# Graph layer and mixture of experts on one core: the adds of the expert outputs move from VectorE to GpSimd, with a new table of positions

## The chip, the cores and the metric

The kernel runs on one core of a Trainium2 chip. The metric is the device time of one execution in microseconds, the median of several runs. A core has five engines with queues of their own: TensorE (PE, matmuls into PSUM), VectorE (DVE), ScalarE (ACT), GpSimd (POOL) and SyncE (SP, which here starts the loads). They meet only at semaphores.

## The reference

`x` is 10000 x 128, `adj` 10000 x 10000, all float32. Two blocks with residuals:

```python
h = item_feat @ W_item.T + b_item
x = x + relu(adj @ h + layernorm(x) @ W_user.T + b_user)

xf = layernorm(x)
probs = softmax(xf @ gate_w + gate_b)              # 8 experts
cw = probs where among the top 2, else 0
for e in range(8):
    y = gelu(xf @ W1[e] + b1[e]) @ W2[e] + b2[e]   # 128 -> 256 -> 128
    out = out + cw[:, e:e+1] * y
x = x + out
```

## The kernel before

**Tiling.** The 10000 rows are cut into 20 blocks of T = 500. A block's sum over the 10000 columns of `adj` is made in 40 positions (NPOS): 39 of 256 columns each and a rest. Pass i (0 to 19) makes block i's product `adj @ h` in the PSUM bank `acc`, and in the same 40 positions the engines do the second layer (tail and experts) of the blocks before. A block's second layer takes two passes: positions 0 to 39 of the pass after its product, and 40 to 79, which are positions 0 to 39 of the pass after that (`p + NPOS`). Pass 0 also makes `h`; after pass 19 a last stretch without loads finishes the second layer of the last two blocks. Passes 2 to 19 are one loop body (`Fori`).

**Precision.** Each float32 product is made of three faster ones: a value is split into a high part (`hi`, a copy by ScalarE into the type fp32r) and a low part (`lo` = value - hi, by VectorE), and TensorE multiplies hi·hi, lo·hi and hi·lo. So for each position ScalarE makes `a_hi` from `raw` (L432, 128x1000), VectorE makes `a_lo` (L574), and TensorE does six matmuls (L784 to L786, two column tiles of three). `raw` and `a_lo` have 8 buffers, `a_hi` has 4.

**What orders the work.** Each engine walks through the positions in its own queue, and does at position p first its part of the product (`split_hi`, `split_lo`, `adj_step`) and then what the table of positions at the top of the file gives it there. A queue is strictly in order: what waits holds all that is behind it. Two waits tie the engines: `split_hi(i, p)` waits until TensorE has finished position p - 4 (`adj_used`), and `adj_step(i, p)` waits for `lo_ready` of p.

**The second layer of a block.** ScalarE takes the Relu out of `acc` at A_RELU (L456), VectorE adds `x` (x1_sb, L620, V_X1), TensorE transposes (T_TURN), VectorE takes mean and variance (V_STATS), GpSimd takes the power -0.5 (`tail(i)`, L394, a 125x4 operation "pow"), VectorE normalises (V_NORM), TensorE transposes back (T_BACK) into `ps_x`. ScalarE makes `xn_hi` (A_NORM, L460), VectorE `xn_lo` (V_LO, L629), ScalarE `xn_sb` (A_XN, L463). TensorE makes the gate's logits (T_GATE), VectorE, ScalarE (A_EXP, L466, which needs another activation table than the gelu) and VectorE (V_LOGITS, V_PROB, V_COMPARE, V_RANK, V_WEIGHT; L636 to L674) the weights. They are turned (T_TRANS), stored to memory (A_SPREAD, A_SEND) and read back spread over all partitions (`spread_sb`, S_SPREAD). Expert e: up step (L853 to L855, 6 matmuls into `ps_z`, at STARTS[e]), gelu (L484, two of 128x500) at STARTS[e] + A_FFN, `g_hi` (L490) at + A_SCALED, `g_lo` (L683) at + V_SCALED, down step (L813 to L815, 6 matmuls into `ps_y`) at DOWNS[e], scale (L692, `t_sb`, two buffers) at SCALES[e], add into `o_sb` (L706) at ADDS[e]; at the end ScalarE starts the store (A_STORE, L495). `xn_hi` may only be overwritten when all up steps of the block before are done:

```python
                if p == A_NORM:
                    act.wait_ge(t_back, i)
                    since(act, z_done, (i - 1) * (E * HH))
```

The same normalising is done for the first layer of the next block (`user`: V_USTATS, GpSimd's `user(i)` at L390, V_UNORM, U_TURN, A_USER, U_DENSE). GpSimd does nothing in the passes but `tail(i)` and `user(i)`.

Of the kernel before, what the change touches and what calls it, by code (L numbers as in the profile page):

```python
# [27 lines left out]
E = 8  # L28
# [3 lines left out]
NB = N // T  # L32
# [6 lines left out]
NPOS = NC + 1  # L39
# [34 lines left out]
def groups_split_at(p):  # L74

    return groups_at(0) if p == 0 else groups_at(p - HLAG) if p > HLAG else ()


T_TURN, T_BACK, T_GATE, T_TRANS = 1, 9, 13, 24
U_TURN, U_DENSE = 30, 38  # L80


STARTS = (15, 21, 24, 30, 37, 39, 43, 49)
DOWNS = (21, 28, 35, 38, 43, 45, 51, 55)
SCALES = (34, 37, 40, 42, 48, 51, 55, 61)
ADDS = (36, 40, 41, 42, 51, 54, 58, 62)

LAST_SCALES = (37, 38, 42, 43, 47, 52, 57, 61)
LAST_ADDS = (38, 42, 43, 44, 52, 57, 61, 61)
SPREADS = 4  # L90
S_SPREAD = (34, 34, 34, 35, 42, 45, 49, 54)
W_SPLIT = 16

A_RELU, A_NORM, A_XN, A_EXP, A_SPREAD, A_SEND, A_STORE, A_USER, A_FFN, A_SCALED = 2, 13, 15, 17, 27, 28, 30, 38, 4, 6
V_X1, V_STATS, V_NORM, V_LO, V_USTATS, V_UNORM, V_SCALED = 2, 4, 6, 12, 10, 31, 6
V_LOGITS, V_PROB, V_COMPARE, V_RANK, V_WEIGHT = 15, 18, 20, 22, 24


def since(engine, semaphore, count):

    if not isinstance(count, int) or count > 0:
        engine.wait_ge(semaphore, count)


def build(nc, adj_main, adj_rem, xT, xR, itemT, item_rem, w_itemT, b_item, w_userT, b_user, gate_w,
# [3 lines left out]
    ALU = mybir.AluOpType  # L109
# [3 lines left out]
    with ExitStack() as ctx:  # L113
        def sb(name, shape, dt=fp32):
            return ctx.enter_context(nc.sbuf_tensor(name, shape, dt))
# [4 lines left out]
        def sem(name):  # L120
            return ctx.enter_context(nc.semaphore(name))
# [28 lines left out]
        x1_sb = sb("x1_sb", [P, T])  # L150
        o_sb = sb("o_sb", [P, T])
# [36 lines left out]
        t_sb = [sb(f"t_sb{s}", [P, T]) for s in range(2)]  # L188
# [47 lines left out]
        x1_ready = sem("x1_ready")  # L236
# [73 lines left out]
        def _(sp):  # L310
# [68 lines left out]
        @block.gpsimd  # L379
        def _(pool):  # L380
            nc.gpsimd.memset(power_sb[:, :], -0.5).then_inc(power_ready, 1)
            for dst, src in consts:
                pool.dma_start(dst[:, :], src).then_inc(const_landed, 16)
            for landed, at, width in w1_pieces:
                pool.dma_start(landed[:, 0:width], w1[:, at:at + width]).then_inc(const_landed, 16)
            pool.wait_ge(power_ready, 1)

            def user(i):
                pool.wait_ge(u_var, i + 1)
                nc.gpsimd.tensor_tensor(rstd_sb[0][:, :], var_sb[0][:, :], power_sb[:, :], ALU.pow).then_inc(u_rstd, 1)  # L390
# [11 lines left out]
            with pool.Fori(1, NB) as i:
                tail(i)
                user(i)
            tail(NB)
# [127 lines left out]
        def _(dve):  # L533
# [50 lines left out]
            def moments(n, rows, stats_done, moments_done, var_done, count):  # L584

                for q in range(Q):
                    last = nc.vector.bn_stats(stats_sb[n][:, q * 6:(q + 1) * 6], rows[:, q * D:(q + 1) * D])
                last.then_inc(stats_done, 1)

                dve.wait_ge(stats_done, count)  # L590
                nc.vector.memset(var_sb[n][:, :], 0.0).then_inc(var_clear, 1)
                for q in range(Q):
                    last = nc.vector.bn_aggr(mv_sb[n][:, q * 2:(q + 1) * 2], stats_sb[n][:, q * 6:(q + 1) * 6])
                last.then_inc(moments_done, 1)
                dve.wait_ge(moments_done, count)
                nc.vector.tensor_scalar(var_sb[n][:, :], quarters(mv_sb[n][:, :], 2)[:, :, 1], EPS, None,  # L596
                                        ALU.add).then_inc(var_done, 1)

            def normalise(n, out, rows, done):
                for q in range(Q):  # L600
                    last = nc.vector.tensor_scalar(out[:, q * D:(q + 1) * D], rows[:, q * D:(q + 1) * D],
                                                   mv_sb[n][:, 2 * q:2 * q + 1], rstd_sb[n][:, q:q + 1],
                                                   ALU.subtract, ALU.mult)
                last.then_inc(done, 1)

            def user(i, p):
                if p == V_USTATS:
# [69 lines left out]
            def experts(i, p):  # L677

                if p - V_SCALED in STARTS:
                    e = STARTS.index(p - V_SCALED)  # L680
                    for j in range(HH):
# [11 lines left out]
                                                   in1=spread_sb[e % SPREADS][:, :], op0=ALU.add,  # L693
                                                   op1=ALU.mult).then_inc(scaled, 1)

            def add(i, p):
                for e in range(E):
                    if p != adds_at(i)[e]:
                        continue
                    dve.wait_ge(scaled, expert(i, e) + 1)  # L700
                    if e == 0:
                        since(dve, stored, i * 16 - 16)
                        dve.wait_ge(x1_ready, i)
                    else:
                        dve.wait_ge(added, expert(i, e))
# [36 lines left out]
        def _(pe):
# [99 lines left out]
            def experts(i, p):  # L842

                if p in STARTS:
# [5 lines left out]
                    for j in range(HH):  # L850
# [89 lines left out]
```

## Time and profile before

| | us |
|---|---|
| median of 3 runs | 1627.57 (1627.29 to 1629.96) |
| profiled execution, its own time | 1627.57 |
| its span | 1625.8 |
| PE busy | 1600.5 (98%) |
| DVE busy | 1487.9 (92%) |
| ACT busy | 1265.7 (78%) |
| POOL busy | 86.1 (5%) |
| DMA, mean rate | 287 GB/s |

Times in rows are from the start of the span. A busy PE need not be a PE at its peak, since matmuls overlap and their ends are modelled: the start of the next one tells more. Each instruction row has its start, its time, its engine, the line of the kernel and what it writes and reads.

### The profile page before, as it was taken

To read this page: it belongs to the slowest core of one execution; us is meant where nothing else is said; L and a number is where in the kernel's file an instruction comes from. 1 tells how busy PE (TensorE), PEld (TensorE's weight loads), DVE (VectorE), ACT (ScalarE), POOL (GpSimd) and SP (SyncE) were. 2 spreads that over 40 slices of the span, in tenths; PEclk is the share of its full clock that TensorE was granted. 3 is DMA by queue.
4 is the path that set the end of the run, shared out by engine and by line. 5 is a ranking of instruction groups with operands and counts; after the bars stand their busy time and mean duration, and the time that the engine had idled before them with its cause. 6 is when DMAs were issued, how large, how long until landed. Compare 5 with 4: busy or idle time off the path is not lost.

```text
span 1625.8 us, 26954 instructions
## 1 busy us (share of the span) xinstructions
PE 1600.5 (98%) x7325; PEld 1323.4 (81%) x7325; DVE 1487.9 (92%) x2324; ACT 1265.7 (78%) x1637; POOL 86.1 (5%) x63
## 2 busy tenths in 40 slices
PE   7999999999999999999999999999999999999997
PEld 6878888888888888888888888888888888888875
DVE  6988999898999999999999899999998989898986
ACT  5777878777878787878787787878787878777865
POOL 2000000000000000000000000000000000000000
PEclk9999999999999999999999999999999999999998
DMA  9999888989898989898989898988989898889842
GB/s 358 345 326 308 280 307 283 305 270 315 270 314 268 315 267 315 270 313 276 316 282 303 283 301 291 291 291 290 301 279 312 275 308 281 306 274 309 275 155 64
DMA packets 148974, 467.05 MB, mean 287 GB/s; under 512 B 16837, under 2 KB 44518, under 8 KB 148954
## 3 DMA queue, kind: packets, MB, share of 16 engines
q1 hardware_dynamic: 144776, 459.00, 84.4%
q10 hardware_dynamic: 3346, 5.51, 0.9%
q0 software_dynamic: 832, 2.30, 0.4%
q8 instruction: 10, 0.16, 0.0%
q14 instruction: 10, 0.08, 0.0%
HBM read 461.30 MB, written 5.44 MB: 287 GB/s over the span
## 4 chain that ended last, share of the span: by engine, by line
issue 91%; PE 3%; POOL 2%; DMA 1%; DVE 1%; ACT 1%; POOLq 0%; ACTq 0%; DVEq 0%
POOL rstd_sb L394 2%; DMA raw<-in_adj_main 1%; PE acc L784 0%; PE acc L785 0%; ACT g_sb L484 0%; PE acc L786 0%; DVE g_lo L683 0%; DMA w_item_sb<-in_w_itemT 0%; ACT a_hi L432 0%; DVE a_lo L574 0%; DVE o_sb L706 0%; PE ps_v L755 0%; PE ps_y L813 0%; PE ps_z L855 0%; PE ps_z L853 0%
## 5 line engine op out<-in xcount | busy, mean ns | idle before, releaser
L432 ACT ACTIVATE a_hi<-raw 128x1000 fp32r<-128x1000 f32 (+1 forms) x800 | 811.1, 1027 | 241.9 <-PE acc L786 183.0
L574 DVE TENSOR_TENSOR a_lo<-raw,a_hi 128x1000 fp32r<-128x1000 f32 x780 | 913.6, 1194 | 71.3 <-ACT a_hi L432 69.9
L784 PE MATMUL acc<-a_hi,h_hi 128*128 128x500 f32 x1560 | 611.6, 392 | 5.3 <-DVE a_lo L574 4.4
L786 PE MATMUL acc<-a_hi,h_lo 128*128 128x500 f32 x1560 | 606.8, 389 | 0.0
L785 PE MATMUL acc<-a_lo,h_hi 128*128 128x500 f32 x1560 | 604.7, 388 | 0.0
L784 PEld LDWEIGHTS acc<-a_hi,h_hi 128*128 128x128 f32 x1560 | 293.3, 188 | 64.0 <-issue 6.8
L786 PEld LDWEIGHTS acc<-a_hi,h_lo 128*128 128x128 f32 x1560 | 293.3, 188 | 59.5
L785 PEld LDWEIGHTS acc<-a_lo,h_hi 128*128 128x128 f32 x1560 | 293.8, 188 | 57.9
L484 ACT ACTIVATE g_sb<-ps_z,b_sb 128x500 f32<-128x500 f32 x320 | 198.0, 670 | 37.2 <-PE ps_y L815 29.8
L683 DVE TENSOR_TENSOR g_lo<-g_sb,g_hi 128x500 fp32r<-128x500 f32 x320 | 201.9, 672 | 22.8 <-ACT g_hi L490 22.8
L490 ACT ACTIVATE g_hi<-g_sb 128x500 fp32r<-128x500 f32 x320 | 179.2, 611 | 0.0
L853 PE MATMUL ps_z<-xn_hi,w_hi 128*128 128x500 f32 x320 | 128.7, 402 | 1.0 <-ACT g_sb L484 0.9
L813 PE MATMUL ps_y<-g_hi,w_hi 128*128 128x500 f32 x312 | 122.0, 391 | 5.1 <-DVE g_lo L683 5.1
L855 PE MATMUL ps_z<-xn_hi,w_lo 128*128 128x500 f32 x320 | 125.6, 393 | 0.0
L854 PE MATMUL ps_z<-xn_lo,w_hi 128*128 128x500 f32 x320 | 124.8, 390 | 0.0
L815 PE MATMUL ps_y<-g_hi,w_lo 128*128 128x500 f32 x312 | 122.0, 391 | 0.0
L814 PE MATMUL ps_y<-g_lo,w_hi 128*128 128x500 f32 x312 | 121.9, 391 | 0.0
L692 DVE SCALAR_TENSOR_TENSOR t_sb<-ps_y,b_sb,spread_sb 128x500 f32<-128x500 f32 x156 | 114.0, 732 | 0.0
L394 POOL TENSOR_TENSOR rstd_sb<-var_sb,power_sb 125x4 f32<-125x4 f32 x20 | 37.8, 1889 | 1248.3 <-DVE var_sb L596 1248.3
L706 DVE TENSOR_TENSOR o_sb<-o_sb,t_sb 128x500 f32<-128x500 f32 x140 | 94.3, 673 | 1.2 <-issue 0.2
L813 PEld LDWEIGHTS ps_y<-g_hi,w_hi 128*128 128x128 f32 x312 | 58.8, 189 | 19.3 <-issue 7.6
L853 PEld LDWEIGHTS ps_z<-xn_hi,w_hi 128*128 128x128 f32 x320 | 60.5, 189 | 17.0 <-issue 4.4
(125 smaller groups left out, 926.7 us busy)
## 6 DMA issues: line engine op xcount, KB each, us to landing
raw<-in_adj_main SPq DMA_DIRECT2D x780, 500.0 KB, 5.2
spread_sb<-scales SPq DMA_DIRECT2D x160, 250.0 KB, 6.9
xr_sb<-in_xR SPq DMA_DIRECT2D x20, 250.0 KB
x_sb<-in_xT SPq DMA_DIRECT2D x20, 250.0 KB, 4.3
out<-o_sb ACTq DMA_DIRECT2D x20, 250.0 KB, 5.9
items<-in_itemT SPq DMA_DIRECT2D x13, 384.0 KB, 8.3
raw<-in_adj_rem SPq DMA_DIRECT2D x20, 156.2 KB, 5.6
g_sb<-in_w POOLq DMA_DIRECT2D x4, 250.0 KB, 6.7
```

The lines of the kernel that those rows point to most:

```text
L432: nc.scalar.activation(a_hi[q][0:rows, 0:cols], raw[s][0:rows, 0:cols], ACT.Copy).then_inc(hi_ready, 1)
L484: nc.scalar.activation(g_sb[e % 2][j][:, :], ps_z[j][:, 0:T], ACT.Gelu, bias=b1_sb[:, e * HH + j:e * HH + j + 1]).then_inc(gelu_ready, 1)
L490: nc.scalar.activation(g_hi[e % 2][j][:, :], g_sb[e % 2][j][:, :], ACT.Copy).then_inc(g_hi_ready, 1)
L574: nc.vector.tensor_tensor(low, whole, val(high), ALU.subtract).then_inc(lo_ready, 1)
L683: nc.vector.tensor_tensor(g_lo[e % 2][j][:, :], g_sb[e % 2][j][:, :], val(g_hi[e % 2][j][:, :]), ALU.subtract).then_inc(g_lo_ready, 1)
L784: nc.tensor.matmul(acc[:, 0:T], w_hi, m_hi, start=(k == 0), stop=False)
L785: nc.tensor.matmul(acc[:, 0:T], w_hi, m_lo, start=False, stop=False)
L786: last = nc.tensor.matmul(acc[:, 0:T], w_lo, m_hi, start=False, stop=False)
L813: nc.tensor.matmul(y, w2_hi[:, cols], hi, start=(j == 0), stop=False)
L853: nc.tensor.matmul(ps_z[j][:, 0:T], w1_hi[:, at:at + P], xn_hi[:, :], start=True, stop=False)
L854: nc.tensor.matmul(ps_z[j][:, 0:T], w1_hi[:, at:at + P], xn_lo[:, :], start=False, stop=False)
L855: nc.tensor.matmul(ps_z[j][:, 0:T], w1_lo[:, at:at + P], xn_hi[:, :], start=False, stop=True).then_inc(z_done, 1)
```

## The change

The add of each expert leaves VectorE's function and becomes part of GpSimd's, with the same waits and operands, as `nc.gpsimd.tensor_tensor`. GpSimd's queue now also walks the positions, with `tail(i)` at P_TAIL = 6, `user(i)` at P_USER = 14, and the adds at ADDS. The last block's table of adds (LAST_ADDS) is gone. The tables of positions are new for all engines.

```diff
-T_TURN, T_BACK, T_GATE, T_TRANS = 1, 9, 13, 24
-U_TURN, U_DENSE = 30, 38
-STARTS = (15, 21, 24, 30, 37, 39, 43, 49)
-DOWNS = (21, 28, 35, 38, 43, 45, 51, 55)
-SCALES = (34, 37, 40, 42, 48, 51, 55, 61)
-ADDS = (36, 40, 41, 42, 51, 54, 58, 62)
+T_TURN, T_BACK, T_GATE, T_TRANS = 2, 9, 14, 23
+U_TURN, U_DENSE = 35, 38
+STARTS = tuple(range(14, 14 + 5 * E, 5))
+DOWNS = tuple(p + 8 for p in STARTS)
+SCALES = (32, 34, 37, 40, 45, 50, 55, 60)
+ADDS = tuple(p + 1 for p in SCALES)
 
-LAST_SCALES = (37, 38, 42, 43, 47, 52, 57, 61)
-LAST_ADDS = (38, 42, 43, 44, 52, 57, 61, 61)
+LAST_SCALES = (37, 38, 42, 43, 47, 52, 57, 60)
-S_SPREAD = (34, 34, 34, 35, 42, 45, 49, 54)
+S_SPREAD = (34, 34, 34, 35, 40, 45, 49, 54)
 
-A_RELU, A_NORM, A_XN, A_EXP, A_SPREAD, A_SEND, A_STORE, A_USER, A_FFN, A_SCALED = 2, 13, 15, 17, 27, 28, 30, 38, 4, 6
-V_X1, V_STATS, V_NORM, V_LO, V_USTATS, V_UNORM, V_SCALED = 2, 4, 6, 12, 10, 31, 6
-V_LOGITS, V_PROB, V_COMPARE, V_RANK, V_WEIGHT = 15, 18, 20, 22, 24
+A_RELU, A_NORM, A_XN, A_EXP, A_SPREAD, A_SEND, A_STORE, A_USER, A_FFN, A_SCALED = 2, 11, 13, 17, 26, 27, 30, 38, 4, 6
+V_X1, V_STATS, V_NORM, V_LO, V_USTATS, V_UNORM, V_SCALED = 2, 5, 8, 12, 13, 34, 7
+V_LOGITS, V_PROB, V_COMPARE, V_RANK, V_WEIGHT = 16, 18, 20, 21, 22
+P_TAIL, P_USER = 6, 14
...
         @block.gpsimd
...
+            def add(i, p):
+                for e in range(E):
+                    if p != ADDS[e]:
+                        continue
+                    pool.wait_ge(scaled, expert(i, e) + 1)
+                    if e == 0:
+                        since(pool, stored, i * 16 - 16)
+                        pool.wait_ge(x1_ready, i)
+                    else:
+                        pool.wait_ge(added, expert(i, e))
+                    nc.gpsimd.tensor_tensor(o_sb[:, :], x1_sb[:, :] if e == 0 else o_sb[:, :], t_sb[e % 2][:, :],
+                                            ALU.add).then_inc(added, 1)
+
+            def one_pass(i, with_finish):
+                for p in range(NPOS):
+                    if p == P_TAIL:
+                        tail(i)
+                    if p == P_USER:
+                        user(i)
+                    if with_finish:
+                        add(i - 1, p + NPOS)
+                    add(i, p)
+
+            one_pass(1, False)
+            with pool.Fori(2, NB) as i:
+                one_pass(i, True)
...
         @block.vector
...
-            def add(i, p):
-                for e in range(E):
-                    if p != adds_at(i)[e]:
-                        continue
-                    dve.wait_ge(scaled, expert(i, e) + 1)
...
-                    nc.vector.tensor_tensor(o_sb[:, :], x1_sb[:, :] if e == 0 else o_sb[:, :], t_sb[e % 2][:, :],
-                                            ALU.add).then_inc(added, 1)
```

## Rows read from the trace of the kernel before

**Rows 1.** Waits from 238.8 to 1571 us: total, times, longest.

```profile
PEld acc L775 <- DVE a_lo L574: 0.9, 4, 0.2
```

**Rows 2.** Line 456, whole span, then from 787 to 867 us.

```profile
L456 ACT ACTIVATE r_sb<-acc,b_user_sb x20: 678/680/681, 89.5 to 1572.2; 128x500 f32<-128x500 f32 x20
...
L456 ACT ACTIVATE r_sb<-acc,b_user_sb x2: 680/680/680, 787.8 to 866.3; 128x500 f32<-128x500 f32 x2
```

**Rows 3.** Window of one pass: PE, PEld, DVE, ACT, POOL busy, PEclk, DMA share, GB/s.

```profile
787.90:866.35 78.45, 78.45 (x359) 64.98 (x358) 73.47 (x115) 62.48 (x81) 3.84 (x2) 1.00 0.89 297
```

**Rows 4.** Groups by form, DVE, whole span: busy, mean ns.

```profile
L706 DVE TENSOR_TENSOR o_sb<-o_sb,t_sb 128x500 f32<-128x500 f32 x140 | 94.3, 673 | 1.2 <-issue 0.2
```

**Rows 5.** Timeline of one pass, 790 to 812 us: start, duration, engine.

```profile
790.46 1.14 ACT L490 ACTIVATE g_hi<-g_sb 128x500 fp32r<-128x500 f32 x2
...
791.48 1.97 ACT L432 ACTIVATE a_hi<-raw 128x1000 fp32r<-128x1000 f32 x2
...
808.88 0.38 PE L784 MATMUL acc<-a_hi,h_hi 128*128 128x500 f32 x1
...
809.14 0.59 ACT L460 ACTIVATE xn_hi<-ps_x 128x500 fp32r<-128x500 f32 x1 [0.81 <-PE ps_z L855]
809.63 1.24 ACT L484 ACTIVATE g_sb<-ps_z,b_sb 128x500 f32<-128x500 f32 x2
810.75 2.09 ACT L432 ACTIVATE a_hi<-raw 128x1000 fp32r<-128x1000 f32 x2
...
810.25 1.19 DVE L574 TENSOR_TENSOR a_lo<-raw,a_hi 128x1000 fp32r<-128x1000 f32 x1
811.36 0.67 DVE L629 TENSOR_TENSOR xn_lo<-ps_x,xn_hi 128x500 fp32r<-128x500 f32 x1
...
811.60 0.40 PE L813 MATMUL ps_y<-g_hi,w_hi 128*128 128x500 f32 x1
```

**Rows 6.** Timeline of the gate's stretch, 815 to 831 us.

```profile
815.66 0.94 PE L832 MATMUL ps_g<-gate_w_sb,xn_sb 128*125 128x8 f32 x8
816.45 0.48 PE L784 MATMUL acc<-a_hi,h_hi 128*128 128x500 f32 x1
...
815.86 1.04 ACT L432 ACTIVATE a_hi<-raw 128x1000 fp32r<-128x1000 f32 x1 [0.30 <-PE acc L786]
816.92 1.28 ACT L466 ACT_TABLE_LOAD   x1
818.21 0.23 ACT L466 ACTIVATE exp_sb<-shift_sb 125x32 f32<-125x32 f32 x1
...
817.19 1.26 DVE L683 TENSOR_TENSOR g_lo<-g_sb,g_hi 128x500 fp32r<-128x500 f32 x2
818.37 0.73 DVE L692 SCALAR_TENSOR_TENSOR t_sb<-ps_y,b_sb,spread_sb 128x500 f32<-128x500 f32 x1
...
830.49 0.42 DVE L663 TENSOR_TENSOR xt_sb<-xt_sb,before_sb 125x256 f32<-125x256 f32 x1
```

**Rows 7.** Timeline of POOL and DVE around two pows.

```profile
795.53 1.20 DVE L574 TENSOR_TENSOR a_lo<-raw,a_hi 128x1000 fp32r<-128x1000 f32 x1
796.65 0.67 DVE L683 TENSOR_TENSOR g_lo<-g_sb,g_hi 128x500 fp32r<-128x500 f32 x1
...
795.68 1.92 POOL L394 TENSOR_TENSOR rstd_sb<-var_sb,power_sb 125x4 f32<-125x4 f32 x1 [64.15 <-DVE var_sb L596]
...
1577.44 0.67 DVE L683 TENSOR_TENSOR g_lo<-g_sb,g_hi 128x500 fp32r<-128x500 f32 x1
...
1577.61 1.37 POOL L394 TENSOR_TENSOR rstd_sb<-var_sb,power_sb 125x4 f32<-125x4 f32 x1 [61.75 <-DVE var_sb L596]
```

**Rows 8.** Timeline of PE after the last Relu.

```profile
1584.80 1.04 PE L832 MATMUL ps_g<-gate_w_sb,xn_sb 128*125 128x8 f32 x8 [0.99 <-ACT xn_sb L463]
...
1587.25 0.76 PE L813 MATMUL ps_y<-g_hi,w_hi 128*128 128x500 f32 x1 [1.41 <-DVE g_lo L683]
...
1589.89 0.62 PE L853 MATMUL ps_z<-xn_hi,w_hi 128*128 128x500 f32 x1
```

More of the change, by code:

```diff
@@ L289, in scales_at @@
             return LAST_SCALES if isinstance(i, int) and i == NB else SCALES
-        def adds_at(i):
-            return LAST_ADDS if isinstance(i, int) and i == NB else ADDS
         def pieces(width):
@@ L400, in _ @@
                 pool.dma_start(landed[:, 0:width], w2[:, at:at + width]).then_inc(w2_landed[n], 16)
[L402 to L405, printed above, removed]
+            def add(i, p):
[22 more added lines that the diff above has]
+                one_pass(i, True)
+            for p in range(NPOS):
+                if p == P_TAIL:
+                    tail(NB)
+                add(NB - 1, p + NPOS)
+                add(NB, p)
+            for p in range(NPOS, 2 * NPOS):
+                add(NB, p)
         @block.scalar
@@ L694, in experts @@
                                                    op1=ALU.mult).then_inc(scaled, 1)
-            def add(i, p):
-                for e in range(E):
-                    if p != adds_at(i)[e]:
-                        continue
-                    dve.wait_ge(scaled, expert(i, e) + 1)
[L701 to L705, printed above, removed]
-                    nc.vector.tensor_tensor(o_sb[:, :], x1_sb[:, :] if e == 0 else o_sb[:, :], t_sb[e % 2][:, :],
-                                            ALU.add).then_inc(added, 1)
             def one_pass(i, with_tail, with_finish):
@@ L719, in one_pass @@
                         experts(i - 1, p + NPOS)
-                        add(i - 1, p + NPOS)
                     if with_tail:
                         experts(i, p)
-                        add(i, p)
                     user(i, p)
@@ L732, in _ @@
                 experts(NB - 1, p + NPOS)
-                add(NB - 1, p + NPOS)
                 experts(NB, p)
-                add(NB, p)
             for p in range(NPOS, 2 * NPOS):
                 experts(NB, p)
-                add(NB, p)
         @block.tensor
```

## The prediction

> **What bounds the kernel now.** I read the waits of the 17 passes from the third Relu to the last first [rows 1], and look in them for one thing: does TensorE wait for another engine? Its matmuls have no line at all; a weight load has one, of 0.9 us in 1332 us. The other engines' waits are the slack of engines that run ahead. The starts of L456, one per pass, give the rhythm [rows 2]: 866.3 - 787.8 = 78.45 us, and 1572.2 - 89.5 = 1482.7 us = 70.6 us for pass 1 + 18 passes of 78.45. The window of one pass [rows 3] shows TensorE busy for 78.45 of 78.45 us at the full clock, VectorE for 73.47, ScalarE for 62.48, GpSimd for 3.84. TensorE bounds passes 2 to 19, and the change takes no matmul away. **In these 18 passes it can win nothing and only lose**: whenever a late a_lo makes TensorE wait, 18 passes pay. Outside them lies the tail after the last Relu, 1625.8 - 1572.2 = 53.6 us, where chains of engines set the time.
>
> **How orders turn into times.** TensorE needs 2.72 us for two positions (808.88 to 811.60 [rows 5], twelve matmuls), so 1.36 for a position, and 1.36 for each further group of six (an up step into ps_z, a down step into ps_y). ScalarE may split position p when TensorE has finished position p-4; VectorE follows, then TensorE wants that a_lo. An engine starts its next operation 0.08 to 0.11 before the last one ends (a_lo 810.25 lasts 1.19, the next starts at 811.36; two a_hi take 1.97, one 1.04). So the steps from start to start are: a_lo 1.11, xn_lo 0.59, xn_hi 0.49, xn_sb 0.5, gelu pair 1.12, g_hi pair 1.03, a_hi 0.93 [rows 5]; g_lo pair 1.18, t_sb (scale) 0.65, L663 and L667 together 0.8 with the wait between them, the two compares before them 0.7, gate matmuls 0.8, table load 1.28, exp 0.14 [rows 6]. A result is taken up 0.03 to 0.05 after it stands, TensorE's after 0.2.
>
> **The change, part by part.**
> *Adds.* 160 adds of 0.673 us [rows 4] leave VectorE; 8 x 0.59 (start to start) = 4.7 us of a pass. VectorE is off the path, so this is worth nothing in the 18 passes. They come to GpSimd, whose queue has room (3.84 busy). Its tail(i) and user(i) now stand between adds; each comes after an add whose scale VectorE issues earlier, so none of them is held for long.
>
> *The shared way into SBUF.* No row shows a 500-wide GpSimd add. But the two small pows tell something [rows 7]. At 795.68 a pow starts while an a_lo runs from 795.53 to 796.73; it takes 1.92 and ends at 797.60, 0.87 after the a_lo's end. At 1577.61 one starts beside a g_lo that ends at 1578.11 and takes only 1.37: it ends at 1578.98, again 0.87 after the VectorE operation. So GpSimd is held until VectorE's operation with two SBUF inputs is over. Does it hold VectorE in turn? The g_lo at 796.65 ran its normal 0.67 beside the rest of the pow, but a 4-wide pow has next to nothing to read. For an add I take that VectorE's next two-input operation waits while the add reads: bounds 0 (VectorE is never held), 0.67 (VectorE's own add; GpSimd not faster) and 0.67 + 0.87 = 1.54. I take h = 1.0, nearer to the row of the same shape. The Trainium skill (SBUF — State Buffer, Who interferes with whom) says that a VectorE instruction with two SBUF inputs and a GpSimd instruction that reads SBUF exclude each other, the later one fully blocked; the pow rows agree for GpSimd, and the g_lo at 796.65 doesn't show it for the whole instruction the other way. The Trainium skill (GPSIMD Engine Reference, Performance versus the Vector engine) has 4497 ns for a 2048-wide add, by proportion an estimate of 1.1 us; with it the sum below is 0.2 x 18 = 4 us higher.
>
> *xn_hi at position 11 instead of 13: wait A.* xn_hi (A_NORM) needs the last up step of the pass before (START 49, at position 9). In before it starts 809.14, 0.26 after TensorE leaves that step (808.88), and ScalarE had waited 0.81 for it [rows 5]; a_hi up to 13 was made already, so nobody cared. Now only a_hi up to 11 is. Count from Z = TensorE leaving that step: xn_hi Z+0.26, a_hi(12) Z+0.75 to 1.79, a_lo(12) Z+1.82 to 3.01. TensorE has positions 10 and 11 (the down step comes at 12, no longer at 11) and wants a_lo(12) at Z+2.72. **Wait A = 0.3 us.** I see no cover.
>
> *xn_sb at 13, ahead of the gelu of expert 7: wait B.* a_hi(13) ends Z+2.73; xn_lo is behind a_lo(12) on VectorE, 2.93 to 3.60; then xn_sb 3.63, gelu pair 4.13, a_hi(14) 5.25 to 6.29, a_lo(14) to 7.51. TensorE: position 12 from 3.01, down, position 13, ready for 14 at 3.01 + 3 x 1.36 = 7.09. **Wait B = 0.4 us.**
>
> *Gate block 14 to 22: wait C.* TensorE from 7.51: position 14, gate 0.8, up 0 (1.45: the matmul after a gate costs 0.09 more), positions 15 to 17, down 7, positions 18, 19, up 1, 20, 21: it wants a_lo(22) at Z+23.35. ScalarE from 6.19: a_hi(15) 0.94, g_hi pair 1.03, a_hi(16) 0.93, a_hi(17) 1.04, a table load 1.28, exp 0.14, a_hi(18) 1.04, the second load (for gelu) 1.28, gelu pair 1.12, a_hi(19) 1.04: a_lo(19) starts at 16.1. Then VectorE is full: a_lo 19, a_lo 20, compares 0.7, scale 7, a_lo 21, ranks 0.8, g_lo pair, a_lo 22. That is 4 x 1.11 + 0.7 + 0.65 + 0.8 + 1.18 + 0.08 = 7.85, end 23.95: 0.6 us late with no hold at all. In before the scale, the add and the ranks were spread over 21, 22 and 24. With holds: the add of expert 6 asks at 9.3, gets in after a_lo(16) at 10.4 and holds L640 (two SBUF inputs) to 11.4, which moves exp by 0.2; the add of expert 7 asks at 20.0, gets in at 21.0 and holds L663 until 22.0, 1.1 us. **Wait C = 0.6 + 0.2 + 1.1 = 1.9 us.** The other six adds fall where VectorE has something to spare (by the same count a_lo(7) ends 0.8 and a_lo(9) 1.3 before they are wanted, their holds counted), so I cost them at nothing; if that cover is gone, each costs up to 1.0.
>
> *The rest.* Up steps every 5 positions, down 8 later, g_lo one position later (V_SCALED 7): each down still comes a position after its g_lo; nothing. Spreads stay at 34, and scale 0 at 32 has some 3 us to spare after a landing of 7. T_TURN 2, V_STATS 5, V_NORM 8, U_TURN 35, V_UNORM 34 keep producer ahead of consumer; nothing. SP's queue is moved nowhere but one spread (42 to 40). Pass 0 and 1 have no older expert 5 to 7 in positions 0 to 22, so waits A to C don't arise there.
>
> *Tail.* Now down 7 of pass 19 starts only at 1587.25 after an idle of 1.41, a matmul taking 0.76 instead of the 0.38 of 808.88, and up 0 of pass 20 follows at 1589.89 [rows 8]. In the new order up 0 follows the gate matmuls (they start at 1584.80 now and take 1.04), and expert 7's down comes behind it: some 4 us earlier than 1589.89. The end loses little: two adds on VectorE after the last scale become one on GpSimd. Holds and the new order of gelus take some back: bounds -7 and 0, I take **-4 us**.
>
> **Sum.** 18 x (0.3 + 0.4 + 1.9 = 2.6) = 47; 1627.6 (the profiled execution, which is also the median; its span is 1625.8) + 47 - 4 = **1671 us**, 2.6% slower. Bounds with h: waits A + B + C are 1.3 at h = 0 and, with two holds on the path, 2.6 + 2 x 0.54 = 3.7 at h = 1.54.
>
> **Rivals.**
> 1. *VectorE is never held* (GpSimd takes what is left): A, B and 0.6 stay, 18 x 1.3 = 23: 1627.6 + 23 - 4 = 1647. For it: the g_lo at 796.65 ran on beside the pow. Against: a pow reads 4 columns.
> 2. *Longer holds*: h = 1.54, 18 x 3.7 = 67: 1691. VectorE would then be busy 73.5 - 4.7 + 8 x 1.54 = 81 us, more than the 78.45 of a pass, and would itself be the bound.
> 3. *The other side: the spare work hides A to C.* If a_hi(12) were not behind xn_hi in time, or TensorE came later to 12, 14 and 22 by other means, only the tail would count: 1627.6 - 4 = 1624, faster. It decides when the waits sum to less than 4/18 = 0.22 us a pass. For it: my counts of A and B are a few tenths, of the size of handovers that I read only to 0.05. Against: A alone is 0.3, and its chain has four links, each with a row.
>
> **Chances.** Forecast (1656 to 1682) 0.45; rival 2 and above 0.12; rival 1 with smaller waits, 1633 to 1656, 0.22; rival 3 with all that lies near it 0.21, of which 0.13 faster by over 0.2% (3.3 us, what this kernel's runs can tell from no change) and 0.08 within. Slower: 0.79. The range takes in both bounds of h and reaches into rival 3: 1628 to 1690.
>
> **What would show it.** TensorE gets a line in the waits of passes 2 to 19, for a_lo L574, 2 to 4 times a pass; Relu to Relu is 81 us, not 78.45; a_hi(12) starts 0.75 after TensorE leaves the last up step; GpSimd's adds take 1.1 to 2.2 us, by how long they are held; L663 or g_lo appears with over 1 us more than its usual time, once per add. If the rhythm stays 78.45, A is wrong; if a_lo, g_lo and L663 keep their durations, h is 0.

## The result, and the profile after

| | before | after |
|---|---|---|
| median, us | 1627.43 (1626.83 to 1629.96, 4 runs) | 1681.94 (1679.02 to 1683.05, 4 runs) |
| profiled execution | 1627.57 | 1680.87 |
| its span | 1625.8 | 1679.0 |

The changed kernel is slower: ratio 1.033, 95% interval 1.0311 to 1.0347. I had forecast 1671. The busy times of after on its page:

```profile
PE 1617.9 (96%) x7325; PEld 1314.1 (78%) x7325; DVE 1519.5 (90%) x2164; ACT 1257.2 (75%) x1637; POOL 386.2 (23%) x223
```

VectorE lost 160 adds of 0.67 us, 107 us in all, and is busy for 32 us *more* than before (1519.5, before 1487.9). So what is left on VectorE takes about 139 us longer.

**Where the 53 us lie.** The lines of after are numbered otherwise than those of before: the Relu L456 is now L482, a_lo L574 is L600, the adj matmuls L784 to L786 are L792 to L794, g_lo L683 is L709, the scale L692 is L718, the gate's L640 is L666 and L663 is L689, and the add is L409. The Relus (the tile `r_sb`) of after:

```profile
L482 ACT ACTIVATE r_sb<-acc,b_user_sb x20: 677/679/682, 90.1 to 1629.3; 128x500 f32<-128x500 f32 x20
```

I count pass 1 from the first Relu to the second, and passes 2 to 19 from the second to the last. The second Relu, first in after and then in before:

```profile
163.22 0.68 ACT L482 ACTIVATE r_sb<-acc,b_user_sb 128x500 f32<-128x500 f32 x1
```

```profile
160.37 0.68 ACT L456 ACTIVATE r_sb<-acc,b_user_sb 128x500 f32<-128x500 f32 x1 [1.39 <-PE acc L775]
```

Against [rows 2] and the spans this gives: up to the first Relu 90.1 (before 89.5), pass 1 73.1 (70.9), passes 2 to 19 (1629.3 - 163.2) / 18 = 81.45 each (78.44), tail 1679.0 - 1629.3 = 49.7 (53.6). The differences are 0.6 + 2.25 + 18 x 3.01 - 3.9 = 53.1, which but for rounding is the whole change in span (53.2). The passes carry it.

Window of one pass in after (columns as in [rows 3]):

```profile
819.40:900.60 81.20, 79.32 (x359) 64.67 (x358) 74.62 (x107) 61.98 (x81) 19.18 (x10) 1.00 0.85 283
```

The clock is full in the pass, as before; PE is busy for 79.32 of 81.20, where [rows 3] had no gap. The waits from 244 to 1625 us, the last 17 passes (us in total, times, longest), name what it waits for:

```profile
ACT xn_hi L486 <- PE ps_z L863: 77.7, 17, 4.9
PEld acc L792 <- DVE a_lo L600: 62.3, 78, 2.0
PE acc L792 <- DVE a_lo L600: 33.1, 55, 1.5
ACT xn_sb L489 <- DVE xn_lo L655: 15.8, 17, 0.9
```

[rows 1] had 0.9 us for a_lo; now a weight load has 62.3, and the matmuls have a line. The first and last row are the two ScalarE instructions that moved two positions forward: they wait up to 4.9 and 0.9 us, once per pass.

**The three stops of a pass.** Matmuls of one position start 0.227 us apart. I measure a stop as the distance of two starts beyond that. Everything is counted from Z, the moment at which TensorE leaves the last up step of the block before; in this pass Z = 835.92. Timeline of after around position 12 (here and below selected rows, PE's among them the last start before the stop and the first behind it):

```profile
835.92 0.39 PE L792 MATMUL acc<-a_hi,h_hi 128*128 128x500 f32 x1
836.17 0.59 ACT L486 ACTIVATE xn_hi<-ps_x 128x500 fp32r<-128x500 f32 x1 [4.32 <-PE ps_z L863]
836.66 1.96 ACT L458 ACTIVATE a_hi<-raw 128x1000 fp32r<-128x1000 f32 x2
837.72 1.20 DVE L600 TENSOR_TENSOR a_lo<-raw,a_hi 128x1000 fp32r<-128x1000 f32 x1 [1.81 <-ACT a_hi L458]
838.41 0.38 PE L794 MATMUL acc<-a_hi,h_lo 128*128 128x500 f32 x1
838.98 0.50 PE L792 MATMUL acc<-a_hi,h_hi 128*128 128x500 f32 x1 [0.19 <-DVE a_lo L600]
```

xn_hi starts at Z+0.25, a_hi(12) at Z+0.74, a_lo(12) at Z+1.80, and TensorE goes on at 838.98, 0.57 after its last start: **stop A is 0.34**. The matmul behind a stop lasts 0.50 instead of 0.39, and the next one starts 0.33 behind it instead of 0.227, so each stop costs 0.1 more than its length.

Around position 14, the same view:

```profile
839.54 0.59 ACT L489 ACTIVATE xn_sb<-ps_x 128x500 f32<-128x500 f32 x1 [0.93 <-DVE xn_lo L655]
840.03 1.24 ACT L510 ACTIVATE g_sb<-ps_z,b_sb 128x500 f32<-128x500 f32 x2
841.15 1.98 ACT L458 ACTIVATE a_hi<-raw 128x1000 fp32r<-128x1000 f32 x2
842.92 0.39 PE L794 MATMUL acc<-a_hi,h_lo 128*128 128x500 f32 x1
843.48 0.50 PE L792 MATMUL acc<-a_hi,h_hi 128*128 128x500 f32 x1 [0.18 <-DVE a_lo L600]
```

xn_sb waited 0.93 on ScalarE with the gelus and a_hi(14) behind it: **stop B is 0.33**. Around position 22:

```profile
855.73 1.19 DVE L600 TENSOR_TENSOR a_lo<-raw,a_hi 128x1000 fp32r<-128x1000 f32 x1
855.89 2.16 POOL L409 TENSOR_TENSOR o_sb<-o_sb,t_sb 128x500 f32<-128x500 f32 x1 [8.47 <-DVE t_sb L718]
856.84 1.50 DVE L689 TENSOR_TENSOR xt_sb<-xt_sb,before_sb 125x256 f32<-125x256 f32 x1
858.71 1.26 DVE L709 TENSOR_TENSOR g_lo<-g_sb,g_hi 128x500 fp32r<-128x500 f32 x2
859.23 0.39 PE L794 MATMUL acc<-a_hi,h_lo 128*128 128x500 f32 x1
859.89 1.19 DVE L600 TENSOR_TENSOR a_lo<-raw,a_hi 128x1000 fp32r<-128x1000 f32 x1
861.14 0.50 PE L792 MATMUL acc<-a_hi,h_hi 128*128 128x500 f32 x1 [1.51 <-DVE a_lo L600]
```

The add of expert 7 waits until the a_lo at 855.73 is over. Then L689, which has two inputs in SBUF too, stands still while the add reads: it takes 1.50. a_lo(22) ends at Z+25.16 (859.89 + 1.19 - 835.92), and **stop C is 1.68** (1.69 in the mean of the 18 passes). A + B + C = 2.36, with 0.1 behind each 2.66 of the 3.01 us.

**The hold, over the whole run.** Rows of after by tile (ns min/median/max):

```profile
L666 DVE TENSOR_TENSOR shift_sb<-logit_sb,top_sb x20: 191/816/825, 116.2 to 1642.8; 125x32 f32<-125x32 f32 x20
...
L689 DVE TENSOR_TENSOR xt_sb<-xt_sb,before_sb x20: 414/1493/1503, 125.2 to 1647.0; 125x256 f32<-125x256 f32 x20
...
L709 DVE TENSOR_TENSOR g_lo<-g_sb,g_hi x320: 659/670/1764, 126.0 to 1672.2; 128x500 fp32r<-128x500 f32 x160
...
L409 POOL TENSOR_TENSOR o_sb<-o_sb,t_sb x140: 1235/2142/3342, 149.9 to 1675.0; 128x500 f32<-128x500 f32 x140
```

L689 goes from 0.414 to 1.493: a hold of 1.08. g_lo's longest is 1.764, also 1.09 over its 0.67. The shortest add is 1.235 and the usual one 2.142: it waits for VectorE first, and then holds it.

**The remaining 0.35 of a pass.** In 11 of the 18 passes there is a further stop at position 7, where I had costed a hold at nothing. Pass 12 of after:

```profile
987.64 1.99 POOL L409 TENSOR_TENSOR o_sb<-o_sb,t_sb 128x500 f32<-128x500 f32 x1
988.41 2.33 DVE L709 TENSOR_TENSOR g_lo<-g_sb,g_hi 128x500 fp32r<-128x500 f32 x2
990.67 2.30 DVE L600 TENSOR_TENSOR a_lo<-raw,a_hi 128x1000 fp32r<-128x1000 f32 x2
991.14 0.39 PE L794 MATMUL acc<-a_hi,h_lo 128*128 128x500 f32 x1
991.91 0.50 PE L792 MATMUL acc<-a_hi,h_hi 128*128 128x500 f32 x1 [0.38 <-DVE a_lo L600]
```

The two g_lo take 2.33 instead of 1.26, and TensorE stops for 0.54 behind them. The mean over the 18 passes is 0.17, with the late start behind it 0.25. The last 0.1 belongs to the rest of the new table (e6 below).

**Pass 1.** Waits of after from 91 to 163.2 us:

```profile
PEld acc L792 <- DVE a_lo L600: 4.3, 7, 1.3
...
ACT xn_hi L486 <- PE ps_x L800: 2.5, 1, 2.5
```

Pass 1 has no up step of an older block, but xn_hi at position 11 waits 2.5 us here for the other thing it needs: `ps_x`, the end of the normalising chain, whose steps had moved back (V_STATS 4 to 5, V_NORM 6 to 8). a_hi(12) is behind it just the same.

### The profile page after: what moved, and what is told of

It is laid out like the page before. It is cut to its first block, busy times and chain, and to the rows that moved or that the text cites. A ratio compares the mean times of both kernels' runs of the same rounds, so it can differ in the third digit from the quotient of the medians.

```text
span 1679.0 us, 27094 instructions
## 1 busy us (share of the span) xinstructions
PE 1617.9 (96%) x7325; PEld 1314.1 (78%) x7325; DVE 1519.5 (90%) x2164; ACT 1257.2 (75%) x1637; POOL 386.2 (23%) x223
## 4 chain that ended last, share of the span: by engine, by line
PE 53%; DVE 21%; issue 14%; ACT 7%; DMA 3%; DVEq 1%; ACTq 0%; POOL 0%; POOLq 0%; SPq 0%
PE acc L792 12%; PE acc L794 11%; PE acc L793 11%; DVE a_lo L600 9%; ACT a_hi L458 4%; DVE g_lo L709 3%; ACT g_sb L510 3%; PE ps_y L821 2%; PE ps_z L863 2%; PE ps_y L822 2%; PE ps_y L823 2%; PE ps_z L861 2%; PE ps_z L862 2%; DVE t_sb L718 2%; DVE xt_sb L689 2%
## 5 line engine op out<-in xcount | busy, mean ns | idle before, releaser
L600 DVE TENSOR_TENSOR a_lo<-raw,a_hi 128x1000 fp32r<-128x1000 f32 x780 | 922.2, 1206 | 123.8 <-ACT a_hi L458 122.6
L792 PE MATMUL acc<-a_hi,h_hi 128*128 128x500 f32 x1560 | 618.4, 396 | 42.2 <-DVE a_lo L600 40.8
L794 PE MATMUL acc<-a_hi,h_lo 128*128 128x500 f32 x1560 | 606.8, 389 | 0.0
L409 POOL TENSOR_TENSOR o_sb<-o_sb,t_sb 128x500 f32<-128x500 f32 x140 | 293.7, 2098 | 535.5 <-DVE t_sb L718 535.1
L792 PEld LDWEIGHTS acc<-a_hi,h_hi 128*128 128x128 f32 x1560 | 293.3, 188 | 131.9 <-DVE a_lo L600 69.9
L794 PEld LDWEIGHTS acc<-a_hi,h_lo 128*128 128x128 f32 x1560 | 293.3, 188 | 60.2
L709 DVE TENSOR_TENSOR g_lo<-g_sb,g_hi 128x500 fp32r<-128x500 f32 x320 | 247.8, 814 | 4.0 <-ACT g_hi L516 3.9
L409 POOL TENSOR_TENSOR o_sb<-x_sb,t_sb 128x500 f32<-128x500 f32 x20 | 39.5, 1976 | 425.7 <-DVE t_sb L718 425.7
L718 DVE SCALAR_TENSOR_TENSOR t_sb<-ps_y,b_sb,spread_sb 128x500 f32<-128x500 f32 x156 | 114.0, 731 | 11.2 <-DMA spread_sb<-scales 8.6
L486 ACT ACTIVATE xn_hi<-ps_x 128x500 fp32r<-128x500 f32 x20 | 11.8, 589 | 88.0 <-PE ps_z L863 85.5
```

The costliest lines, as they stand in the source:

```text
L409: nc.gpsimd.tensor_tensor(o_sb[:, :], x1_sb[:, :] if e == 0 else o_sb[:, :], t_sb[e % 2][:, :], ALU.add).then_inc(added, 1)
L600: nc.vector.tensor_tensor(low, whole, val(high), ALU.subtract).then_inc(lo_ready, 1)
L709: nc.vector.tensor_tensor(g_lo[e % 2][j][:, :], g_sb[e % 2][j][:, :], val(g_hi[e % 2][j][:, :]), ALU.subtract).then_inc(g_lo_ready, 1)
L792: nc.tensor.matmul(acc[:, 0:T], w_hi, m_hi, start=(k == 0), stop=False)
L794: last = nc.tensor.matmul(acc[:, 0:T], w_lo, m_hi, start=False, stop=False)
```

## The experiments

Pass 1, passes 2 to 19 and tail are worked out from the `r_sb` rows and the span, as above. Stops are means over the 18 passes, without the 0.1 behind each; p7 is the stop at position 7.

| kernel | median us | ratio to before (95%) | pass 1 | pass 2 to 19 | tail | A, B, C; p7 |
|---|---|---|---|---|---|---|
| before | 1627.4 | | 70.9 | 78.44 | 53.6 | none |
| after | 1681.94 | 1.033 (1.0311 to 1.0347) | 73.1 | 81.45 | 49.7 | 0.34, 0.33, 1.69; 0.17 |
| e1 table alone | 1660.15 | 1.0207 (1.019 to 1.0224) | 72.5 | 80.51 | 46.6 | 0.34, 0.34, 0.99; 0 |
| e2 GpSimd alone | 1627.56 | 1.0007 (0.9997 to 1.0016) | 70.25 | 78.43 | 53.5 | none |
| e3 norm back | 1648.55 (one run) | | 71.3 | 79.85 | 49.0 | 0, 0, 0.93; 0.19 |
| e4 adds of 4 columns | 1645.43 (one run) | | 72.8 | 79.93 | 42.9 | 0.34, 0.34, 0.41; 0 |
| e5 scale 7 later | 1649.02 (one run) | | 72.4 | 79.78 | 49.5 | 0.34, 0.33, 0; 0.18 |
| e6 e1, three positions back | 1621.62 | 0.9971 (0.9959 to 0.9982) | 70.9 | 78.55 | 45.3 | none |
| e7 after, three positions back | 1630.11 | 1.0018 (1.0009 to 1.0027) | 71.0 | 78.92 | 48.2 | 0, 0, 0; 0.27 |
| e8 adds of 250 columns | 1656.21 (one run) | | 72.9 | 80.41 | 45.3 | 0.34, 0.34, 0.92; 0 |
| e9 before, DOWNS[7] later | 1622.7 | 0.9977 (0.9966 to 0.9987) | 70.3 | 78.41 | 49.7 | none |

Two parts of the kernel were changed at once, so each was done alone first. The theory: three positions of the table cost stops A, B and C, and the shared way into SBUF makes C longer. The rivals: the table's cost is spread over everything, or the engine does it alone.

The columns can be added up: 78.55 (e6, no stop) plus the stops plus 0.1 for each gives 78.55 + 1.67 + 0.3 = 80.52 for e1 (80.51), 78.55 + 1.09 + 0.3 = 79.94 for e4 (79.93) and 78.55 + 1.60 + 0.3 = 80.45 for e8 (80.41). The stops, with the 0.1 behind each and the 0.1 that e6's 78.55 has over before, are the whole loss of a pass.

**e1_adds_on_vector.** The new table, but the adds stay in VectorE's queue (shown against after).

```diff
+LAST_ADDS = tuple(p + 1 for p in LAST_SCALES)
...
         @block.gpsimd
-                    nc.gpsimd.tensor_tensor(o_sb[:, :], x1_sb[:, :] if e == 0 else o_sb[:, :], t_sb[e % 2][:, :],
...
         @block.vector
+                    nc.vector.tensor_tensor(o_sb[:, :], x1_sb[:, :] if e == 0 else o_sb[:, :], t_sb[e % 2][:, :],
```

> New table of positions, but the adds stay on VectorE (at the new ADDS). Theory 'table and holds' (the prediction's): waits A and B at positions 12 and 14 stay at 0.34 and 0.33 us, wait C before position 22 loses the two holds but gets the add's 0.59 into VectorE's queue: 0.6 + 0.6 = 1.2; each stop costs 0.1 more in the matmul behind it. A pass is 78.45 + 0.34 + 0.33 + 1.2 + 0.3 = 80.6 us, the whole 18 x 2.2 = 39 less 4 for the tail over before: about 1662. g_lo, L663 and L640 have their old durations. Rival 'it is GpSimd alone': a pass is back at 78.45 and the time at 1624.

Measured 1660.15. A and B are there unchanged, C is 0.99 (I had expected 1.2), and there is no stop at position 7. So 33 of the 54 us come from the table alone, with the adds where they always were.

**e2_old_table_gpsimd.** The adds on GpSimd, and every position of the table as in before (the diff shows those of the adds and of GpSimd).

```diff
-SCALES = (32, 34, 37, 40, 45, 50, 55, 60)
-ADDS = tuple(p + 1 for p in SCALES)
+SCALES = (34, 37, 40, 42, 48, 51, 55, 61)
+ADDS = (36, 40, 41, 42, 51, 54, 58, 62)
...
-P_TAIL, P_USER = 6, 14
+P_TAIL, P_USER = 5, 12
```

> The table of before, but the adds on GpSimd (tail at 5, user at 12). Theory 'table and holds': eight holds of 1.08 us replace eight adds of 0.59 on VectorE, 3.9 us more of its time in a pass, 77.4 of 78.45; with a_lo 1.2 to 1.6 us ahead at every position some holds show: a pass of 78.5 to 79.5, the whole 1628 to 1647. Rival 'it is GpSimd alone': a pass of 81 and 1675 or more. Rival 'it is the table alone': 78.45 and 1627.

Measured 1627.56: no change. The waits of its passes have no line for TensorE. A row by tile, and after it a window of one pass:

```profile
L710 DVE TENSOR_TENSOR g_lo<-g_sb,g_hi x320: 660/671/1748, 121.7 to 1617.1; 128x500 fp32r<-128x500 f32 x160
```

```profile
790.00:868.40 78.40, 78.40 (x358) 64.93 (x357) 74.00 (x107) 62.41 (x81) 23.73 (x11) 1.00 0.88 293
```

The holds are there (g_lo up to 1.748), and PE is still busy for the whole pass: a hold costs only where an a_lo has nothing to spare. Since GpSimd alone costs nothing here and the table alone 33 us, the other 21 of the 54 come only from both together: C is 0.7 longer in after than in e1, the stop at position 7 is there, and the tail is 3.1 us longer. VectorE's busy time is 74.00 against the 73.47 of [rows 3]: what the eight adds gave free, the holds took.

**e3_norm_back.** After, with xn_hi and xn_sb at their old positions.

```diff
-A_RELU, A_NORM, A_XN, A_EXP, ... = 2, 11, 13, 17, ...
+A_RELU, A_NORM, A_XN, A_EXP, ... = 2, 13, 15, 17, ...
```

> The changed kernel with A_NORM and A_XN back at 13 and 15. Theory: waits A and B (0.34 + 0.33 and 0.1 behind each, 0.87 a pass) vanish, and wait C shrinks too, since a_hi(14) to a_hi(19) come about 1.6 us earlier and TensorE only 0.9: from 1.7 to about 1.0. A pass of 81.45 - 0.87 - 0.7 = 79.9, the whole 28 us less, 1653. Rival (A and B are only the first places where an overloaded VectorE shows): the same 3 us a pass move to other positions, 1680.

Measured 1648.55, 4.5 less than expected. The passes came as expected (79.85 for 79.9); what more it gained is in pass 1 (1.8 us), the stretch to the first Relu (0.9), the tail (0.8) and the rest of the passes. A and B are gone. C fell from 1.69 to 0.93 (0.75 to 1.03), as expected, by two different shifts. ScalarE's exp, behind which a_hi(18) and all that follows stand, starts 1.59 earlier after Z in the mean of the passes (11.58 in after, 9.99 here), and a_lo(22) ends 1.64 earlier; TensorE starts position 21 only 0.87 earlier, by A, B and the 0.1 behind each. The difference, 0.77, is what C lost. The exp of one pass in after (Z = 835.92), then in e3 (Z = 820.85):

```profile
847.50 0.23 ACT L492 ACTIVATE exp_sb<-shift_sb 125x32 f32<-125x32 f32 x1 [0.21 <-DVE shift_sb L666]
```

```profile
830.90 0.23 ACT L492 ACTIVATE exp_sb<-shift_sb 125x32 f32<-125x32 f32 x1 [0.70 <-DVE shift_sb L666]
```

It waits for the gate's L666 in both. Of its 1.59, 0.45 is L666 itself, which takes 0.81 in the passes of after and 0.36 here. Before the gate's first operation VectorE idles here for 0.28 to 0.46, until the gate's matmuls are done; that the add of expert 6 reads in part during that time fits the shorter L666, but no run tests it.

**e4_narrow_adds.** After, but each add takes only 4 of the 500 columns: nearly all of the sum over the experts is left out. The waits and the count of instructions stay; what is gone is the reading.

```diff
-                    nc.gpsimd.tensor_tensor(o_sb[:, :], x1_sb[:, :] if e == 0 else o_sb[:, :], t_sb[e % 2][:, :],
+                    nc.gpsimd.tensor_tensor(o_sb[:, 0:4], x1_sb[:, 0:4] if e == 0 else o_sb[:, 0:4], t_sb[e % 2][:, 0:4],
...
+            nc.vector.memset(o_sb[:, 48:T], 0.0)
```

> The changed kernel with every GpSimd add cut to 4 of 500 columns, so the other columns of the sum are left out. Theory: a 4-wide add reads next to nothing, so VectorE is not held: g_lo, L640 and L663 are back at 0.67, 0.19 and 0.42; A and B stay 0.34 and 0.33; C falls from 1.7 to 0.5 or 0.6. A pass of 78.45 + 0.34 + 0.33 + 0.6 + 0.3 = 80.0, the whole about 1653. Rival (GpSimd holds by the instruction, not by what it reads): durations and time stay, 1680.

Measured 1645.43, 8 less than expected, most of it in the tail, which I had left as it was; the passes are 79.93 for 80.0. Its tiles:

```profile
L710 DVE TENSOR_TENSOR g_lo<-g_sb,g_hi x320: 666/671/680, 124.6 to 1638.1; 128x500 fp32r<-128x500 f32 x160
...
L409 POOL TENSOR_TENSOR o_sb<-o_sb,t_sb x140: 200/1083/1421, 148.5 to 1640.8; 128x4 f32<-128x4 f32 x140
```

No g_lo is longer than 0.68: no hold left, though the narrow adds still wait for VectorE (1083 where 200 is enough). C is 0.41, and that is what the new order costs without any hold. The tail fell by 6.8 us; it follows the width of the adds (49.7 at 500 columns, 45.3 at 250 in e8, 42.9 here), so some of them lie on the path there.

**e5_scale7_later.** After, with the last scale and its add two positions later, as the old table has them to within one.

```diff
-SCALES = (32, 34, 37, 40, 45, 50, 55, 60)
+SCALES = (32, 34, 37, 40, 45, 50, 55, 62)
```

> The changed kernel with scale and add of expert 7 two positions later (62 and 63), so that neither the scale (0.65 us) nor the add's hold (1.08) lies between a_lo(19) and a_lo(22). Theory: wait C (1.7) vanishes with its 0.1, A and B stay at 0.34. A pass of 81.45 - 1.8 = 79.65, the whole 32 us less, about 1649. Rival (VectorE is simply overloaded, so the time moves to the next place): a pass stays over 81.

Measured 1649.02, as expected. C is gone, and A, B and the stop at position 7 are as they were. In the waits from 250 to 1560 us the longest of a matmul for a_lo is 0.3.

e3 and e5 each take away the stops of their part (e3 some of C besides): A and B come from A_NORM and A_XN, C from SCALES[7], which also sets ADDS[7]. A_NORM and A_XN were only moved together; that A is the one's and B the other's is read from the timeline.

**e6_vector_both** and **e7_gpsimd_both.** Those three positions undone, with the adds on VectorE and on GpSimd.

```diff
-SCALES = (32, 34, 37, 40, 45, 50, 55, 60)
+SCALES = (32, 34, 37, 40, 45, 50, 55, 62)
...
-A_RELU, A_NORM, A_XN, A_EXP, ... = 2, 11, 13, 17, ...
+A_RELU, A_NORM, A_XN, A_EXP, ... = 2, 13, 15, 17, ...
```

> The new table, adds on VectorE, with the three causes undone: A_NORM 13, A_XN 15, scale 7 at 62 and its add at 63. Theory: no stop is left, a pass is 78.45 as before, and the shorter tail of the new order (46.6 us after the last Relu instead of 53.5) remains: about 1627 - 6 = 1621, faster than before by 0.3 to 0.4%. Rival (the evenly spaced table is worse in itself): 1630 or more.

> The changed kernel with the same three undone, adds on GpSimd. Theory: A, B and C gone, what is left is the small stop before position 7 behind the hold of expert 4's add (0 to 0.5 in some passes, 0.2 on average): 78.65 a pass, and the tail of 49: 1627 + 4 - 4 = 1627, the same as before and 4 to 7 us behind the kernel with the adds on VectorE. Rival (holds cost by themselves wherever they fall): 1640 or more.

e6 takes 1621.62, faster than both kernels. The rest of the new table costs 0.1 us a pass (78.55) and gains in the tail, 45.3 against 53.6. e7 takes 1630.11, 3 us more than expected. Its profiled execution is the longest of its 11, 1633.39: there the passes take 78.92 where 78.65 had been expected (18 x 0.27 = 4.9 us), the stretch to the first Relu 91.8, and the tail 48.2 instead of 49. In 12 of the passes TensorE still stops at position 7, for 0.16 to 0.55.

So the stop at position 7 needs the full hold: it is there in after, e3, e5 and e7, and gone where the adds are on VectorE (e1, e6) or read less (e4, e8). For the stretch to the first Relu, e3, e4, e5 and e8 have 89.0 to 89.3 with the same code up to there, after 90.1 and e7 91.8: it differs from execution to execution, and the +0.6 of after can't be put down to the change.

**e8_half_adds.** After, with adds of 250 columns: half of the sum over the experts is left out.

```diff
-                    nc.gpsimd.tensor_tensor(o_sb[:, :], x1_sb[:, :] if e == 0 else o_sb[:, :], t_sb[e % 2][:, :],
+                    nc.gpsimd.tensor_tensor(o_sb[:, 0:250], x1_sb[:, 0:250] if e == 0 else o_sb[:, 0:250], t_sb[e % 2][:, 0:250],
```

> The changed kernel with every GpSimd add cut to 250 of 500 columns, so half of the sum is left out. Theory: the hold goes with the columns read: L663 takes 0.42 + 0.55 = 0.95 instead of 1.50, a held g_lo 1.2 instead of 1.75; wait C lies between 0.4 (4 columns) and 1.7 (500): about 1.05; 80.6 a pass, about 1660. Rival (a fixed hold for any add of some size): as the changed kernel, 1680.

Measured 1656.21, where 1660 was expected; C is 0.92, and the tail is 4.4 shorter than in after. Its tiles:

```profile
L710 DVE TENSOR_TENSOR g_lo<-g_sb,g_hi x320: 660/671/1209, 124.6 to 1648.1; 128x500 fp32r<-128x500 f32 x160
...
L409 POOL TENSOR_TENSOR o_sb<-o_sb,t_sb x140: 712/1612/2802, 148.9 to 1650.8; 128x250 f32<-128x250 f32 x140
```

The longest g_lo is 0.54 over its normal time, where 500 columns gave 1.09 and 4 columns nothing. The hold goes by the columns that the add reads, 2.1 to 2.2 ns for each, and not by some fixed price. C is 0.51 above the 0.41 of e4: one such hold. For after, 0.41 + 1.08 = 1.49, and 0.2 remains to 1.69. The prediction had 0.2 there for L666's hold by way of the exp, and the traces show it. The exp of e4 (Z = 822.51):

```profile
833.90 0.23 ACT L492 ACTIVATE exp_sb<-shift_sb 125x32 f32<-125x32 f32 x1
```

It starts at Z+11.39 without a wait for L666, in e4 and in e8, where L666 takes 0.19 and 0.28; in after L666 takes 0.81, and the exp waits 0.21 for it and starts at Z+11.58 (row under e3).

**e9_down7_later.** Before, with the down step of the last expert one position later. Up 0 of the next block comes first then, as in the new table.

```diff
-DOWNS = (21, 28, 35, 38, 43, 45, 51, 55)
+DOWNS = (21, 28, 35, 38, 43, 45, 51, 56)
```

> The kernel before with one number changed: the down step of expert 7 at 56 instead of 55, so that it comes behind the up step of the next block's expert 0 and not ahead of it. Theory (the tail is shorter since that up step no longer waits for expert 7's g_lo): passes stay 78.43, the tail after the last Relu goes from 53.6 to about 49.5, the whole 1623, faster by 0.25%. Rival (the tail is shorter through the evenly spaced experts as a whole): tail 53, the whole 1627.

Measured 1622.7, as expected, with passes of 78.41. The tail falls by 3.9 us, from 53.6 to 49.7. Its last Relu starts at 1571.2, and its timeline has up 0 and down 7 of the tail:

```profile
1584.75 0.47 PE L853 MATMUL ps_z<-xn_hi,w_hi 128*128 128x500 f32 x1
...
1586.31 0.46 PE L813 MATMUL ps_y<-g_hi,w_hi 128*128 128x500 f32 x1
```

Counted from the last Relu, up 0 starts at 13.55 instead of 17.69 (1584.75 - 1571.2; 1589.89 - 1572.2 by [rows 2, 8]), 4.1 us earlier, and the down matmul behind it no longer takes 0.76. One number in one table gives as much in the tail as the whole change did, at no cost in the passes. e6 and e9 beat before by about the same; 1621.6 and 1622.7 come from two comparisons, with intervals that overlap.

## Why the prediction was right, and by how much it was short

The sign, the bound and the mechanism of the three stops held; three smaller steps didn't, all towards too little. 1671 was 11 us short of the median, and 1681.9 lies at the very end of the narrower range (1656 to 1682). By its steps:

- **What bounds the kernel.** TensorE in passes 2 to 19, so that these can only lose: right. e4 shows it best: in a window of one pass (803.5 to 883.4 us) VectorE is busy for 69.0 us, 4.5 less than in [rows 3], and the pass is longer, not shorter. No run has passes under 78.41.
- **Wait A**, forecast 0.3: 0.34, with a_hi(12) at Z+0.74 (forecast Z+0.75). **Wait B**, 0.4: 0.33. e3 takes both away by moving the two instructions back. What each added behind it, the 0.1 by which the second matmul after the stop starts late, was left out: three stops make 0.3 a pass, 18 x 0.3 = 5.4 us.
- **Wait C**, forecast 1.9 = 0.6 + 0.2 + 1.1: 1.69. a_lo(22) ends at Z+25.16, where 23.95 + 0.2 + 1.1 = 25.25 had been counted, so the chain was right and TensorE's arrival 0.2 later than counted (A's and B's 0.1 are that). The part without a hold is 0.41 (e4), not 0.6; L666's 0.2 and L689's 1.08 came as counted.
- **The hold h**, 1.0 taken between 0 and 1.54: 1.08 for 500 columns. No row fixed it between these bounds, so that it came so near is in part luck. Rival 1 (VectorE is never held, 1647) falls by L689 and g_lo in after. e4, where only the hold was taken out, is what it describes, and stands at 1645.4. Rival 2 (1.54) falls by the same rows. The Trainium skill (SBUF — State Buffer, Who interferes with whom) says that a VectorE instruction with two SBUF inputs contends with a GpSimd instruction that reads SBUF; after, e4 and e8 agree, and measure the price by the width of the read.
- **"The other six adds ... I cost them at nothing".** This term was mis-sized: the cover of 0.8 that was counted at a_lo(7) is gone in 11 of 18 passes, by up to 0.54, and 18 x 0.25 = 4.5 us come from there. TensorE never stops at position 9. The bound "up to 1.0 each" was written down, but no part of it went into the sum.
- **"The rest"** of the table, costed at nothing, takes 0.1 a pass (e6: 78.55), 2 us.
- **"Pass 0 and 1 ... waits A to C don't arise there"** was wrong: pass 1 lost 2.25 us. I had looked at A only by way of the older block's up steps. The same instruction has a second wait, for `ps_x`, and that one ends last in pass 1 (2.5 us). e3 brings pass 1 to 71.3, e5 to 72.4.
- **The tail**, forecast -4: -3.9. The reason given, up 0 ahead of down 7, is confirmed by e9, which makes that change alone and also gets -3.9. That -3.9 meets the forecast is partly luck: without GpSimd's holds and longer adds the new table's tail would be 46.6 (e1), another 3.1 less.
- **Rival 3** (all of it hidden, 1624) falls for this kernel: A, B and C are all there. With three positions put back they are gone, and then the tail decides: 1621.6 with the adds on VectorE (e6), 1630.1 with them on GpSimd (e7), where position 7 still stops.
- **The signs** named came: the line in TensorE's waits, 81.45 for 81, a_hi(12) at Z+0.74, and over 1 us more on L689 and some g_lo. Only the adds go beyond the 1.1 to 2.2 us named, up to 3.34.

The terms that make up the 10.5 us between 1670.4 (1627.6 + 46.8 - 4) and the profiled 1680.87: passes 54.3 instead of 46.8, 7.5 (5.4 behind the stops, 4.5 at position 7, 2 for the rest of the table, less 18 x 0.24 = 4.3 by which A + B + C fell short of 2.6, to rounding); pass 1, 2.25; the first stretch 0.6; tail 0.1.

Still open: why the waiting add is sometimes passed over (below), why L666 is held for less in e3, and why the stop at position 7 comes and goes from pass to pass.

## What to carry to other kernels

In a kernel whose queues are in order, look up for each moved instruction every wait that it carries, and what stands behind it in its queue; an operation put two positions forward, ahead of its input, costs the bound engine a few tenths of a microsecond each pass, though it is itself off the path. Taking work away from an engine that isn't the bound wins nothing, and here GpSimd gave all of it back as holds of VectorE (73.5 and 74.0 us busy per pass): ask where the neighbours have two inputs in SBUF and how much time the next consumer has to spare. Count the steady passes and the tail apart: the tail can win (here 4 us) while the passes lose over ten times as much (54), and then the tail's part may be had alone, by one number.

## What the runs showed of the hardware

- The hold of VectorE by GpSimd goes by the columns that GpSimd's add reads: 1.08 us at 500, 0.54 at 250, none to be seen at 4. It is shorter than the add itself, whose shortest are 1.235, 0.712 and 0.200 us (after, e8, e4).
- An operation with one tensor input in SBUF and two per-partition scalars was held too, by 0.96 us; in e8 its longest is 0.761 and in e4 0.345. The row of after by tile:

```profile
L627 DVE TENSOR_SCALAR xr_sb<-xr_sb,mv_sb,rstd_sb x80: 328/336/1301, 77.9 to 1617.8; 125x128 f32<-125x128 f32 x80
```

  The Trainium skill (SBUF — State Buffer, Who interferes with whom) names `tensor_scalar` among the operations that can enter a mode with two ports and then contend; this row agrees with that, though no run here tells the mode from the reading of the scalars.
- A waiting add isn't always let in between two operations of VectorE. The timeline of after, around the add of expert 5:

```profile
833.55 1.18 DVE L600 TENSOR_TENSOR a_lo<-raw,a_hi 128x1000 fp32r<-128x1000 f32 x1
833.71 3.33 POOL L409 TENSOR_TENSOR o_sb<-o_sb,t_sb 128x500 f32<-128x500 f32 x1 [7.58 <-DVE t_sb L718]
834.66 1.25 DVE L709 TENSOR_TENSOR g_lo<-g_sb,g_hi 128x500 fp32r<-128x500 f32 x2
```

  The add ends at 837.04, 1.13 after both g_lo are over: it stood behind all three, though it was there before the g_lo. At 855.89 another add was let in at the first seam, ahead of L689. The Trainium skill (SBUF — State Buffer, Who interferes with whom) says that issue order decides who blocks; the rows at 833.55 don't fit that, and what decides stays open.
- After a stop of 0.33 to 1.7 us the second matmul starts 0.33 behind the first instead of 0.227, 0.1 late, at a granted clock of 1.00 in that pass.
